# A gated cross-attention and feed-forward block: another order of TensorE's work behind the last scores, and the rounding of h partly on ScalarE

**Profiler page.** How to read it: one execution, slowest core, us unless ns; L and a number is a source line. 1 busy time by engine, 2 the same in 40 slices (tenths; PEclk the granted TensorE clock), 3 DMA queues, 4 the chain that set the end, 5 groups by cost and what they waited for, 6 DMA issues and landing times.

```text
span 248.2 us, 4518 instructions
## 1 busy us (share of the span) xinstructions
PE 207.4 (84%) x1452; PEld 165.7 (67%) x1452; DVE 190.0 (77%) x434; ACT 149.4 (60%) x450; POOL 151.3 (61%) x222
## 2 busy tenths in 40 slices
PE   1799899989999999998998999899989778233553
PEld 1677788688978877886796788688778554102331
DVE  2587556689786669988988998898899852799951
ACT  2256627737557597759658865966786564554131
POOL 0416626639866478787777878886877860516530
PEclk9999999999999999999999999999999999755557
DMA  6999994000000000000000000000000000000001
GB/s 197 295 219 183 325 387 176 0 0 3 1 3 0 3 3 0 3 0 0 24 1 0 25 0 0 4 21 0 4 22 0 3 21 0 0 0 0 21 25 33
DMA packets 11358, 12.41 MB, mean 50 GB/s; under 512 B 3936, under 2 KB 10336, under 8 KB 11104
## 3 DMA queue, kind: packets, MB, share of 16 engines
q1 hardware_dynamic: 10432, 11.44, 16.6%
q10 hardware_dynamic: 896, 0.61, 0.8%
HBM read 11.00 MB, written 1.05 MB: 49 GB/s over the span
## 4 chain that ended last, share of the span: by engine, by line
PE 44%; DVE 22%; POOL 12%; issue 11%; ACT 8%; DMA 1%; DVEq 0%; SPq 0%; POOLq 0%; ACTq 0%
PE bank_pair L805 7%; PE bank_score L883 5%; POOL h_small L434 4%; DVE h L1233 3%; PE bank_lat L907 3%; DVE z L1209 3%; PE bank_swap L808 3%; DVE neg_max L1296 3%; PE bank_prob L895 3%; POOL prob_room L489 3%; ACT prob_room L653 3%; PE bank_ff L922 3%; PE bank_ff L961 2%; POOL qcat L412 2%; POOL qcat L410 2%
## 5 line engine op out<-in xcount | busy, mean ns | idle before, releaser
L653 ACT ACTIVATE prob_room<-bank_score,neg_max 128x128 f32<-128x128 f32 x128 | 45.3, 369 | 24.4 <-DVE neg_max L1296 24.3
L489 POOL TENSOR_TENSOR prob_room<-prob_room,rsum 128x512 f32<-128x512 f32 x32 | 33.3, 1040 | 26.7 <-DVE rsum L1304 26.4
L410 POOL TENSOR_TENSOR qcat<-qcat,turned 64x256 f32<-64x256 f32 x32 | 30.8, 963 | 11.9 <-DVE turned L1144 11.9
L883 PEld LDWEIGHTS bank_score<-kcat,qcat 128*128 128x128 f32 x256 | 33.7, 192 | 2.3
L805 PE MATMUL bank_pair<-qcT,wcat 96*128 96x128 f32 x256 | 34.0, 276 | 0.0
L883 PE MATMUL bank_score<-kcat,qcat 128*128 128x128 f32 x256 | 33.7, 275 | 0.0
L641 ACT COPY probT_room<-bank_prob 128x512 f32<-128x512 f32 x32 | 19.0, 593 | 21.7 <-PE bank_prob L895 21.5
L805 PEld LDWEIGHTS bank_pair<-qcT,wcat 96*128 96x128 f32 x256 | 31.1, 192 | 0.4 <-DVE wcat L1129 0.2
L412 POOL TENSOR_TENSOR qcat<-qcat,turned 64x256 f32<-64x256 f32 x32 | 29.6, 925 | 2.5
L1140 DVE TENSOR_TENSOR qcat<-bank_pair,cst 128x512 f32<-128x512 f32 x32 | 21.6, 675 | 10.5 <-PE bank_swap L808 10.5
L922 PE MATMUL bank_ff<-m_sb,latT 128*128 128x256 f32 x112 | 27.2, 386 | 0.0
(11 more groups left out here) (164 smaller groups left out, 440.1 us busy)
## 6 DMA issues: line engine op xcount, KB each, us to landing
wo<-in_L_xattn_W_o SPq DMA_DIRECT2D x1, 2048.0 KB, 18.6
w_sb<-in_L_ffn_w SPq DMA_DIRECT2D x2, 1024.0 KB, 9.5
out_x<-y SPq DMA_DIRECT2D x8, 128.0 KB, 1.7
wuq<-in_L_xattn_W_uq SPq DMA_DIRECT2D x1, 768.0 KB, 11.3
ctx_all<-in_ctx ACTq DMA_DIRECT2D x2, 256.0 KB, 4.7
x_all<-in_x SPq DMA_DIRECT2D x2, 256.0 KB, 4.5
cst<-in_consts SPq DMA_DIRECT2D x1, 512.0 KB, 6.6
x_all<-in_x SPq DMA_DIRECT2D x1, 512.0 KB, 8.0
```

The lines of the kernel that those rows point to most:

```text
L410: nc.gpsimd.tensor_tensor(odd, odd, add_odd, ALU.add).then_inc(pair_half, 1)
L489: nc.gpsimd.tensor_tensor(p, p, rsum[:, k % 2, :].unsqueeze(2).broadcast_to([P, GROUP, kts * P]), ALU.mult).then_inc(prob_scaled, 1)
L653: last = nc.scalar.activation(prob_of(n, kts)[:, j, :], src[:, j, :], ACT.Exp, bias=neg_max[:, k % 2, j:j + 1], accum_out=esum[:, k % 2, j ...
L883: last = nc.tensor.matmul(bank[:, j * kts * P:(j + 1) * kts * P], qcat[:, k, hh // 2, hh % 2, :], kcat[:, b, hh % 2, 0:kts * P], start=Fal ...
```

**Timings so far.**

| what | value |
|---|---|
| time, median of 3 runs | 250.22 us (249.87 to 250.37) |
| the profiled execution: its own time | 250.01 us |
| the profiled execution: its span | 248.2 us |
| busy: PE, DVE, ACT, POOL | 207.4, 190.0, 149.4, 151.3 us |
| stretch 205 to 212 us, busy: PE, DVE, ACT, POOL | 5.69, 1.48, 3.57, 0.00 us |
| stretch 212 to 221 us, busy: PE, DVE, ACT, POOL | 2.55, 8.70, 4.78, 3.60 us |
| stretch 226 to 233 us, busy: PE, DVE, ACT, POOL | 3.86, 6.78, 2.24, 4.06 us |
| stretch 233 to 240 us, busy: PE, DVE, ACT, POOL | 3.86, 5.89, 2.24, 2.59 us |
| granted clock of TensorE up to 212 us / 212 to 221 / 221 to 240 | 1.00 / 0.60 / 0.50 |

**Reference program.**

```python
x = x + tanh(g_xattn[0]) * xattn(layernorm(x), ctx, seg, W...)   # softmax under a mask of 9 positions, low-rank q, k, v
x = x + tanh(g_ffn[0]) * ffn(layernorm(x), w1, b1, ln_g, ln_b, w2, b2)

def act_quant(x):
    scale = 127.0 / clip(max(abs(x), -1), 1e-05)
    return clip(round(x * scale), -128, 127) / scale
def bitlinear158(x, w, b):
    return act_quant(rms_norm(x)) @ weight_quant(w).T + b
def ffn(x, ...):
    h = silu(bitlinear158(x, w1, b1))        # 256 -> 1024
    h = gelu(h)
    h = layer_norm(h, ln_g, ln_b)
    return bitlinear158(h, w2, b2)           # 1024 -> 256
```

**Change tried.** TensorE's order in `after` is new. ScalarE gets `scale_h`, which scales and rounds h of tiles F-3 and F-2, and the second half (512 columns) of h of tile F-1. VectorE's `quantise_h` is replaced in `after` by `invert_h`, which ends with the reciprocal, and for tile F-1 also rounds the first half. TensorE's second group of transposes of the last tile waits for ScalarE's half.

```diff
+            def scale_h(c):
+                part = halves[1] if last_tile(c) else slice(0, INNER)
+                act.wait_ge(h_inverse, c - (F - 3) + 1)
+                nc.scalar.activation(h[:, slot(c), part], h[:, slot(c), part], ACT.Copy, bias=MAGIC,
+                                     scale=hs(QMUL)).then_inc(hq_second if last_tile(c) else hq_ready, 1)
...
                     tanh(F - 1)
                     gelu(F - 1)
+                    scale_h(F - 3)
                     for r in range(2):
                         copy_h(F - 3, r)
                     sum_squares(F - 2)
+                    scale_h(F - 2)
                     for r in range(2):
                         copy_h(F - 2, r)
                     sum_squares(F - 1)
+                    scale_h(F - 1)
                     for r in range(2):
                         copy_h(F - 1, r)
...
                 if r == 0:
                     pe.wait_ge(hq_ready, c + 1)
+                elif last_tile(c):
+                    pe.wait_ge(hq_second, 1)
...
                 def after():
-                    attn_out(F - 1, range(STEPS - lag))
                     transpose_x(F - 2)
                     for k in range(STEPS - lag, STEPS):
-                        if k == STEPS - 1:
+                        transpose_probs(F - 1, k, kts)
+                        if k == STEPS - lag:
                             up(F - 2)
-                        transpose_probs(F - 1, k, kts)
-                        if k > STEPS - lag:
-                            attn_out(F - 1, range(k - 1, k))
+                        else:
+                            attn_out(F - 1, range(1, 2))
                         values(F - 1, k, kts)
+                        if k == STEPS - lag:
+                            attn_out(F - 1, range(1 if lag == 2 else STEPS - 1))
+                    if lag == 2:
+                        attn_out(F - 1, range(STEPS - 2, STEPS - 1))
                     attn_out(F - 1, range(STEPS - 1, STEPS))
                     pe.wait_ge(z_done, 2 * (F - 1))
                     transpose_x(F - 1)
...
+            def invert_h(c, between=None):
+                dve.wait_ge(h_ready, c + 1)
+                amax = absmax(h[:, slot(c), :], hs)
+                if between:
+                    between()
+                dve.wait_ge(h_floor, c + 1)
+                dve.wait_ge(dve_link, amax)
+                nc.vector.tensor_scalar(hs(YMAX), hs(AMAX), 1.0 / QMAX, hs(FLOOR), ALU.mult, ALU.max).then_inc(h_scale, 1)
+                dve.wait_ge(h_scale, c + 1)
+                nc.vector.reciprocal(hs(QMUL), hs(YMAX)).then_inc(h_inverse, 1)
+                if last_tile(c):
+                    src = h[:, slot(c), halves[0]]
+                    dve.wait_ge(h_inverse, c - (F - 3) + 1)
+                    nc.vector.tensor_scalar(src, src, hs(QMUL), MAGIC, ALU.mult, ALU.add).then_inc(hq_ready, 1)
...
-                    quantise_h(F - 3)
+                    invert_h(F - 3)
                     layer_norm_h(F - 2)
-                    quantise_h(F - 2, lambda: (moments_h(F - 1), output(F - 3)))
+                    invert_h(F - 2, lambda: (moments_h(F - 1), output(F - 3)))
                     layer_norm_h(F - 1)
-                    quantise_h(F - 1, lambda: output(F - 2))
+                    invert_h(F - 1, lambda: output(F - 2))
                     output(F - 1)
```

More of the change, by code:

```diff
@@ L252, in build @@
         h_scale = sem("h_scale")
+        h_inverse = sem("h_inverse")
+        hq_second = sem("hq_second")
         h_deq_ready = sem("h_deq_ready")
```

**Outcome.** Faster: a run takes 0.64% less time than it did.

The kernel with the change takes 248.58 us (median of 19 runs, 247.43 to 250.39), the kernel before 250.22 us (median of 19 runs, 248.74 to 251.31). The ratio is 0.9936 with a 95% interval of 0.9917 to 0.9956, so it is faster by 1.6 us.

The account below looks back on a forecast made before the run. Behind the last scores TensorE, waiting for ScalarE's copies, sets the end up to 212 us, then VectorE to about 233. 250.2 - 1.6 (residual earlier) - 0.2 (tail) = 248.4 us, range 247.7 to 249.2.

Parts of the forecast that it names:

- TensorE sets the end up to the last residual, and loses time to waits for ScalarE's copies: Behind the last scores, up to 212 us: TensorE sets the end and waits twice for ScalarE's copies, 0.73 and 0.47 us.
- How the 1.6 us was split: Ahead of the last residual: 1.20 us from two filled waits, 0.65 from early transposes, less 0.4, plus perhaps 0.15.
- Filling the wait ahead of the values of step 2: TensorE behind the last scores: the up product, needing only ScalarE's copy of x, fills this wait of 0.73 us.
- The early transposes of x and of the probabilities: Moved ahead of 203.40, into TensorE's 1.34 us wait: about 0.65 us, less 0.4 because up starts near 203.8.
- Filling the wait ahead of the last output product: Output product of step 2 fills TensorE's 0.47 us wait; the last product no longer starts cold, perhaps 0.15 us more.
- The tail moves as one with the residual: From the last tile's residual to about 233 us VectorE is busy nearly without a break, so the tail shifts with it.
- The tail gains another 0.2 us by the rounding: Behind the last residual: scaling on ScalarE for F-3 and F-2, shared for F-1, gains about 0.2 us beyond the shift.
- Tile F-3: In the tail: TensorE delayed 0.3 us, VectorE has 0.75 us more room; rounding scale of F-2 about 0.1 us earlier.
- Tile F-2: In the tail: ScalarE's longer pass puts 0.3 us on the chain, leaving 0.2 us late.
- The last tile: In the tail, tile F-1: both engines share the work, and TensorE starts after 0.4 us instead of 0.75.
- The length of the scaled copy: In the tail: scaling on ScalarE costs about its pass over 1024 columns, 1.06 us, against VectorE's 0.75.
- The rival, a table load for each scaled copy, making 252.2 us: In the tail: the scaled copy needs another function table, three 1.28 us loads on the chain; slower by over 0.2%: 0.03.

**Why the prediction was right in its sum, and where a step of it missed.**

The forecast was 248.4 us within 247.7 to 249.2; 248.58 was measured. The main cause is the new order of TensorE: between the last scores and the last tile's residual it shortened the stretch from 11.07 to 9.35 us. With TensorE's new order alone, VectorE rounding all of h as before, the kernel took 248.55 us (ratio to the kernel before 0.9917, interval 0.9884 to 0.9950); with the rounding on ScalarE alone and the old order it took 249.99 us (ratio 0.9991, interval 0.9965 to 1.0017).

That the time came so near to 248.4 us is partly luck. The forecast gain of 1.8 us was made up of 1.6 us by the order, which measured 1.72, and 0.2 us in the tail, which measured 0.11 us the other way. The two errors partly cancel.

- **TensorE sets the end up to the last residual, and loses time to waits for ScalarE's copies.** Right. The waits of 0.73 us ahead of the values of step 2 and 0.47 us ahead of the last output product are both gone, and the stretch is 1.72 us shorter where 1.6 was forecast. The Trainium skill, in "TensorE: Matmul & The Clock Gate", section "Part 2: What happens when you issue a matmul", says that matmuls stay in program order and only weight loads are pulled ahead. The trace agrees: in the kernel before, TensorE idled 1.34 us ahead of the output products while the transposes of x, whose input was written by 200.94 us, stood behind them and started at 205.24; their weights were loaded from 205.02 on, while the last of these products ran. In the changed kernel they started at 203.82, right behind the down product ahead of them.
- **How the 1.6 us was split.** The sum held better than its terms. Filling the wait ahead of the values of step 2 was put at 0.73 us. Moving the up product alone into that wait brought 0.39 us (the stretch fell from 11.07 to 10.68 us): the up product (the first feed-forward product of tile F-2) is longer than the wait, so the values started 0.28 us later than before. At its old place it had covered ScalarE's copy of the latents of step 2, which TensorE's next output product now came up against, and the work up to the last values took 0.20 us more; that all of this comes from the copy is not shown. The early transposes of x and of the probabilities were put at 0.65 less 0.40, thus 0.25 us. Placing them, up and the values ahead of the first output products brought another 0.78 us (10.68 to 9.90), as the idle time of 1.34 us became two of 0.53 and 0.22 us and TensorE's work stood so that it covered that copy again. Together the two terms were put at 0.98 us and measured 1.17; 0.11 of the difference is that up starts 2.83 us behind the last negated maximum's start and not 2.94 (the forecast had it start at 203.8), since ScalarE's copy of x begins before its copy ahead of it has ended (205.13 us, against 204.88 plus 0.38). Filling the wait ahead of the last output product was put at 0.47 us, and at 0.15 more because that product no longer starts behind idle time. With the output product of step 2 no longer kept back for that wait, the wait of 0.47 us was there again and the stretch was 0.55 us longer: 0.55 us where 0.62 was forecast.
- **The tail moves as one with the residual.** Right. From the last residual to the instruction that computes the rounding scale of tile F-3 it took 13.33 us before and 13.34 after, and 13.34 or 13.35 in five more variants of the kernel, whether the stretch ahead was 9.35 or 11.07 us long.
- **The tail gains another 0.2 us by the rounding.** This step missed: the tail got 0.11 us longer (32.98 to 33.09 us). Its three terms add up to 0.15 us and were rounded up to 0.2. Tile F-3 was put at a gain of 0.1 us and gave 0.01 (7.24 to 7.23 us from its scale to that of F-2): VectorE had been held by its own work, and now its output of F-3 waits 0.66 us for TensorE, which started later. Tile F-2 was put at a loss of 0.3 us and lost 0.38 (6.84 to 7.22 us). The last tile was put at a gain of 0.35 us and gave 0.27 (5.57 to 5.30 us). Two durations were too low: ScalarE's scaled copy of 1024 columns was taken as 1.06 us, from a pass that squares, and took 1.15; VectorE's half pass was taken as 0.4 us and took 0.49, because half the columns do not halve its 0.75.
- **The length of the scaled copy.** The Trainium skill, in "ScalarE: Activation LUTs", section "What ACT_TABLE_LOAD costs", gives 186 ns + 0.833 ns per column, and about 93 ns more for each operand that is read per partition. The scaled copy has one such operand, the squaring pass none. By that an estimate for the copy is 1.13 us at 1024 columns and 0.71 us at 512. The trace agrees, with 1.15 and 0.72 us.
- **The part that is worth having.** With only the last tile shared between the two engines, and tiles F-3 and F-2 rounded on VectorE as before, the tail was 32.72 us long against 33.09, and the kernel took 247.95 us (ratio to the kernel before 0.9907, interval 0.9879 to 0.9934). That interval overlaps the one of the whole change (0.9917 to 0.9956), so the 0.37 us rests on the traces and not on the times. Handing F-2 to ScalarE freed 0.75 us of VectorE at a place where VectorE then idles: it waits 0.94 us for the down product of F-2 without the hand-over and 1.63 us with it.
- **The rival, a table load for each scaled copy, making 252.2 us.** It did not happen. The tail of the changed kernel has one table load of 1.28 us, ahead of the gelu at 211.90 us, as before. The same page of the Trainium skill, section "Table sets: the hidden batching unit", says that copy is in every set of functions; the trace agrees.

**What to carry to other kernels.**

On an engine that works in program order, look for waits of a few tenths of a microsecond behind a producer's copy, and move independent work that is ready into each of them: three such moves gave 0.39, 0.78 and 0.55 us here. Do not book the whole wait as gain: a product that is longer than the wait makes what follows later (0.28 us here), and at its old place it may have covered another wait (0.20 us here). Handing a pass to a slower engine pays where both can work on halves side by side on the chain (0.27 us), and costs its extra duration where the whole pass stays on the chain (0.38 us), however much room the first engine gains.

**What the runs showed of the hardware that was not expected.**

Early in the program, long before the change, the profiled execution of the changed kernel lost 1.9 us against that of before. TensorE waits there for the load of W_uv. The timeline row of the first weight transpose of the kernel before, and its window from 26 to 30 us (length of the window, busy us of PE, PEld, DVE, ACT, POOL with the number of instructions, PE's granted clock, DMA share, GB/s):

```profile
26.86 0.27 PE L785 MATMUL bank_score<-cst,wuq 96*128 96x96 f32 x1 [0.45 <-ACT kvc L549]
...
26.00:30.00 4.00, 3.29 (x32) 2.89 (x31) 3.37 (x10) 2.91 (x7) 2.38 (x2) 1.00 1.11 342
```

The same of the kernel after, window 27 to 31 us:

```profile
27.94 0.39 PE L797 MATMUL bank_score<-cst,wuq 96*128 96x96 f32 x1 [2.39 <-DMA wuk_wuv<-in_L_xattn_W_uv]
...
27.00:31.00 4.00, 3.06 (x17) 3.09 (x18) 1.67 (x5) 0.97 (x2) 2.97 (x2) 0.57 1.11 342
```

TensorE stood idle for 2.39 us instead of 0.45, and the granted clock behind it was 0.57 over 4 us (mostly at 1.2 GHz, the lower of its two levels) instead of 1.00 (2.4 GHz), so that the first weight transpose took 0.39 us instead of 0.27. The transposes began 1.08 us later (27.94 against 26.86) and the first product behind them 2.06 us later (30.95 against 28.89): the slower transposes cost about as much as the late load. Of the seven kernels whose traces were kept only this one shows it; in the other six TensorE idled 0.45 to 0.81 us there and was granted 1.00. With the up product alone moved it waited for the same load for 0.81 us at the full clock. What makes the clock fall was not tested. The times of the 19 runs of the changed kernel fit: the three with a mean granted clock of 0.926 to 0.928, the profiled one among them, took 249.92 to 250.39 us, and the sixteen with 0.932 to 0.942 took 247.43 to 249.05 us. So this is one source of the spread of single times, while the stretches behind it repeat within 0.02 us where the work is the same. Another one seen is the clock rising within the last down product, which with the new order alone took 1.72 us instead of 1.89.
